# Holding GpSimd's key and value preparation back until the layer norm in front of it has been written

**Trace summary.** How to read it: one execution, slowest core, us unless ns; L and a number is a source line. 1 busy time by engine, 2 the same in 40 slices (tenths; PEclk the granted TensorE clock), 3 DMA queues, 4 the chain that set the end, 5 groups by cost and what they waited for, 6 DMA issues and landing times.

```text
span 1076.2 us, 16996 instructions
## 1 busy us (share of the span) xinstructions
PE 892.1 (83%) x5433; PEld 680.3 (63%) x5434; DVE 556.2 (52%) x1643; ACT 464.3 (43%) x1024; POOL 347.7 (32%) x428
## 2 busy tenths in 40 slices
PE   6989999799999577887777998886997688977784
PEld 5546667655367366666456887666887476764673
DVE  2326667650001487676557777411332788766353
ACT  4755554457553343433314665532333254542221
POOL 4002223127102655326102331273222743101442
PEclk9989999989999798999888999897999598997897
DMA  7423543201946223338300000421111100000123
GB/s 224 113 86 132 184 159 107 64 12 59 340 174 188 72 63 86 85 90 259 73 0 1 1 2 4 139 85 55 54 59 42 46 19 15 2 1 10 48 64 105
DMA packets 91743, 89.44 MB, mean 83 GB/s; under 512 B 9847, under 2 KB 79227, under 8 KB 89211
## 3 DMA queue, kind: packets, MB, share of 16 engines
q1 hardware_dynamic: 80091, 47.63, 15.4%
q0 software_dynamic: 8656, 20.22, 5.9%
q10 hardware_dynamic: 2928, 20.71, 5.0%
HBM read 50.02 MB, written 37.24 MB: 81 GB/s over the span
## 4 chain that ended last, share of the span: by engine, by line
PE 60%; DVE 17%; ACT 7%; POOL 6%; issue 6%; DMA 4%; ACTq 0%; SPq 0%; DVEq 0%; POOLq 0%
PE psum L983 6%; PE psum L1268 6%; PE psum L970 6%; PE psum L1128 6%; PE psum L1043 4%; POOL rows L827 4%; PE psum L999 4%; PE psum L1277 4%; PE psum L1115 3%; PE psum L1020 2%; PE psum L1401 2%; DVE rs L1938 2%; PE psum L1388 2%; PE psum L1103 2%; ACT RH L1474 1%
## 5 line engine op out<-in xcount | busy, mean ns | idle before, releaser
L756 POOL TENSOR_TENSOR PN<-RA,rs_w 128x616 f32<-128x616 f32 x64 | 80.1, 1254 | 212.0 <-DVE rs_w L1939 210.6
L1474 ACT ACTIVATE RH<-psum 128x384 f32<-128x384 f32 (+6 forms) x236 | 102.6, 477 | 75.7 <-PE psum L1115 40.1
L999 PE MATMUL psum<-R,xnT 128*128 128x308 f32 x256 | 81.8, 459 | 9.4 <-DVE RA L1932 6.9
L827 POOL DMA_INDIRECT rows<-XN,to_row x64 | 62.6, 978 | 69.1 <-DVE texp L2109 32.8
L1128 PE MATMUL psum<-RH,R 128*72 128x128 f32 x640 | 84.6, 283 | 0.0
L1938 DVE TENSOR_REDUCE rs<-RA 128x8 f32<-128x616 f32 x64 | 50.4, 787 | 62.7 <-ACT RA L1535 62.7
L970 PE MATMUL psum<-RH,CT 97*128 97x512 f32 (+1 forms) x160 | 75.5, 597 | 4.2 <-ACT RH L1474 1.4
L1128 PEld LDWEIGHTS psum<-RH,R 128*72 128x72 f32 x640 | 77.3, 151 | 0.0
L1268 PE MATMUL psum<-mxT,RH 128*128 128x128 f32 x496 | 71.8, 290 | 6.1 <-DVE RH L2174 2.1
L1474 ACT ACTIVATE R<-psum 128x385 f32<-128x385 f32 (+2 forms) x114 | 59.2, 533 | 29.9 <-PE psum L983 17.6
L983 PE MATMUL psum<-CT,RM 96*128 96x385 f32 (+1 forms) x192 | 69.0, 520 | 1.7 <-ACT nwv L1474 1.7
(11 more groups left out here) (278 smaller groups left out, 1814.4 us busy)
## 6 DMA issues: line engine op xcount, KB each, us to landing
RP<-u SPq DMA_DIRECT2D x32, 576.0 KB, 4.2
u<-RV ACTq DMA_DIRECT2D x10, 1024.0 KB, 4.2
u<-RM ACTq DMA_DIRECT2D x8, 1024.0 KB, 4.0
RW<-in_L_ffn_w_dram SPq DMA_DIRECT2D x16, 256.0 KB, 2.9
R<-in_L_ffn_experts_w_dram SPq DMA_DIRECT2D x16, 256.0 KB, 5.7
rows<-zero_tile POOLq DMA_DIRECT2D x1, 2560.0 KB, 12.9
RV<-rows SPq DMA_DIRECT2D x40, 64.0 KB
outs<-row_out POOLq DMA_DIRECT2D x40, 64.0 KB
```

Of the source, the lines that this page charges most:

```text
L756: g.tensor_tensor(by_key, z, spread(rs, 2, NK), ALU.mult).then_inc(pn_ready, 1)
L827: g.indirect_dma_start(R.rows[:, :], bass.IndirectOffsetOnAxis(ap=to_row[k][:, t:t + 1], axis=0), xn_ids[:, t, :] if R.n == 2 else XN[:, t ...
L999: last = mm(bank[u][:, 0:QW], xnT[b % 2][:, :], T_all[:, b * KW + u * QW:b * KW + (u + 1) * QW], start=True, stop=True)
L1474: return a(o, i, ACT.Copy)
```

**Timings so far.**

| | before |
|---|---|
| median of the timed runs | 1085.25 us |
| the profiled execution's own time | 1077.87 us |
| its span | 1076.2 us |
| TensorE matmul, busy | 892.1 us (83%) |
| VectorE, busy | 556.2 us (52%) |
| ScalarE, busy | 464.3 us (43%) |
| GpSimd, busy | 347.7 us (32%) |
| chain that ended last | PE 60%, DVE 17%, ACT 7%, POOL 6%, issue 6%, DMA 4% |

**Task.**

```python
def _layernorm(x, axis=-1, eps=1e-05):
    m = jnp.mean(x, axis=axis, keepdims=True)
    v = jnp.var(x, axis=axis, keepdims=True)
    return (x - m) / jnp.sqrt(v + eps)
...
x = x + _L1_xattn_ref(_layernorm(x), ctx_768, ...)          # heads of 64
x = x + _L1_ffn_ref(_layernorm(x), w_gate, w_up, w_down)    # norm_all(1), then the gated MLP
x = x + _L2_xattn_ref(_layernorm(x), ctx_768, ...)          # heads of 8
x = x + _L2_ffn_ref(_layernorm(x), ...)                     # norm_all(2), top-2 of 8 experts + shared
x = x + _L3_xattn_ref(_layernorm(x), ctx_768, mask, ...)    # heads of 8
x = x + _L3_ffn_ref(_layernorm(x), ...)
```

**Modification.** Two waits are added to GpSimd's program. Before the head of attention 2 it now also waits for all 16 tiles of `norm_all(1)`; before the head of attention 3 it also waits for all 16 tiles of `norm_all(2)`. Its instructions, their order and every other engine's program stay as they are.

```diff
                 if L.nar_n == 0:
                     pool.wait_ge(y_psum, 2 * NB)
+                    pool.wait_ge(xn_kept, 2 * NB)
                     c.link(g.memset(R1[:, 34 * 512:34 * 512 + VBD_RING * VRING], 0.0))
                     for ring in range(VBD_RING):
                         g.tensor_copy(vbd_near(ring)[:, :, :, 8:9], rowmask[:, :, :].rearrange("p c (j o) -> p c j o", o=1))
                 else:
                     pool.wait_ge(n_o, L.n0)
                     pool.wait_ge(n_s, 2 * L.n0)
+                    pool.wait_ge(xn_kept, 3 * NB)
                 pool.wait_ge(emptied, STAGE_END[f"kv{L.n}"])
                 for b in range(KBD_RING):
                     keys(L, b)
```

**Estimate beforehand.** The prediction took VectorE's norm to bound the kernel where the change acts. Gains of 3.7 us in the first norm and about 1.6 usable in the second summed to 5.3 us, giving 1079.5 us, range 1071 to 1086.

**Outcome.** The kernel now needs 0.86% less time.

The changed kernel takes 1074.45 us (median of 20 runs, 1069.39 to 1083.25) against 1086.86 us (20 runs, 1077.65 to 1089.5). The ratio is 0.9914, with a 95% interval of 0.9887 to 0.994: a gain of 9.4 us, between 6.5 and 12.3. The ratio is not the quotient of the two medians, which lie 12.4 us apart: the single times of the kernel before spread from 1077.65 to 1089.5 us and their median falls near the upper end. The two means, 1085.07 and 1075.69 us, differ by 9.4. The forecast was 1079.5 us, from a gain of 5.3.

What follows compares the result with a forecast made beforehand.

Steps and rivals of the forecast that it cites:

- Both norms are on the path and do the same work; the first loses 3.7 us in its small steps.: First norm on VectorE: small steps fall from 6.00 to the second norm's 2.30 us once GpSimd's key products move, gaining 3.7 us.
- some 0.4 us for each small step: VectorE's norms beside GpSimd's mask products: each small VectorE instruction is held up by some 0.4 us.
- the two engines hold each other up: Both norms: VectorE and GpSimd delay each other where GpSimd's mask products run, some 0.4 us for each small VectorE instruction.
- The second norm gains 1.9 us, of which TensorE can use 1.6, since its first transposes start late.: Second norm's sixteen scalings: 6.49 us fall to the first norm's 4.55, gaining 1.9 us, about 1.6 usable by TensorE.
- The delayed work costs nothing.: GpSimd's 8 us for attention 2 fit before 23.32 us idle; attention 3's keys, 3.58 us, finish before the routing's small steps.
- the feared case, 1087 us: GpSimd's eight delayed microseconds hold up the MLP's first multiplies, the second gain is lost in waits for weights or scatter: 1087 us.
- Everything saved reaches the end.: After both norms: all 5.3 us, 0.5%, lie on the path, since the gated MLP and the routing follow directly.
- the first term: First norm's small steps on VectorE: 6.00 less 2.30, 3.7 us gained.
- the second 1.3 us larger: The forecast's second term, the second norm's scalings: 6.49 less 4.55, 1.9 us gained, about 1.6 usable by TensorE.

**Why the prediction held, and what it undersized.**

**The main cause of the 9.4 us gained is the overlap of GpSimd's preparation with VectorE's layer norms, which the change removes.** Before the change a small VectorE step on 128x16 took 0.58 to 0.66 us beside GpSimd's products and 0.17 us without them; after it every one takes 0.17 to 0.18. The first norm, from the last addition to x to the last scaling, went from 12.40 to 8.34 us. With only the first of the two waits it took 8.35 us and the kernel was 8.0 us faster (interval 4.1 to 11.9). With GpSimd's key products computed three times it took 16.50 us and the kernel was 8.6 us slower (4.4 to 13.0). DMA traffic is not what slows the steps: the 16 DMA engines were as busy beside the slow ones (share 1.01) as beside the fast ones (1.02).

The Trainium skill, "SBUF — State Buffer", section "SBUF: two separate sides", says that VectorE and GpSimd share one pair of ports, which one of them holds for a whole instruction while the other is blocked, and which VectorE wants for instructions with two SBUF inputs (beside a GpSimd instruction that reads SBUF) or in a two-port mode. The trace agrees: a `tensor_scalar` that started at 507.95 us, beside a memset of GpSimd that ran from 506.53 to 508.56, ended at 508.59 after 0.64 us instead of 0.17. That GpSimd is blocked in its turn shows only faintly: its five key products took 3.33 us beside the first norm, as they do alone, and 3.58 us beside the second.

Step by step:

- *Both norms are on the path and do the same work; the first loses 3.7 us in its small steps.* Right. They went from 6.00 to 2.30 us. The forecast put the hold-up at some 0.4 us for each small step: eight of the eleven were held, by 0.41 to 0.49 us, and the other three took 0.17 to 0.23. It also had the two engines hold each other up, and here GpSimd lost nothing. The prediction left out that one of the first norm's scalings was held too: sixteen took 4.55 us and take 4.19 when nothing is beside them. The first norm's gain is 4.06 us.
- *The second norm gains 1.9 us, of which TensorE can use 1.6, since its first transposes start late.* Undersized. The clean pace was taken from the first norm's 4.55 us, which was itself disturbed. The scalings went from 6.49 to 4.19 us, 2.3 us less, TensorE's transposes from 4.17 us (669.04 to 673.21) to 1.97 us, and the first scatter came 2.98 us sooner after the last addition. TensorE used 2.2 of the 2.3 us: the late start of its first transposes cost 0.1 us, not 0.3. Another 0.7 us, which no term of the forecast had, came from the router's products behind the transposes: 4.36 us before, with the clock falling to 0.80 on average, and 3.64 after, at 1.00. The gain seems to need a high TensorE clock just before. In another profile of the unchanged kernel the key projection ran at the low clock, 4.47 us instead of 2.34, GpSimd started behind the norm, and there was no overlap to remove. With the second wait alone the timed runs showed no gain (ratio 1.0018, interval 0.9984 to 1.0051), though its profile had the shorter norm. The windows of the router's products, before and then after (us, busy us and count of each engine, granted clock of TensorE, DMA share, GB/s):

```profile
673.21:677.40 4.19, 4.19 (x33) 4.19 (x33) 0.00 (x0) 0.60 (x1) 0.00 (x0) 0.80 0.12 30
```

```profile
672.97:676.44 3.47, 3.47 (x34) 3.47 (x34) 0.00 (x0) 0.79 (x2) 3.08 (x5) 1.00 0.11 29
```

- *The delayed work costs nothing.* Right. It began 8.5 us behind the last addition to x (519.10 against 510.64), where the forecast had some 8.9. On VectorE two multiplies of the gated MLP lie beside GpSimd's products and take 0.69 us, as before. They read PSUM and one SBUF tensor. GpSimd still had 13.22 us of idle time before its next instruction, and the keys of attention 3 were done at 676.05 us, before the routing's first step at 676.54. So the feared case, 1087 us, did not come.
- *Everything saved reaches the end.* Not all of it, in these profiles. In both profiles of the changed kernel the MLP's first products ran at the low clock, and the first multiply came 5.1 us after the last scaling instead of 3.2. In the profile before, the low clock fell into TensorE's wait and its transposes, which the scalings paced, and cost nothing. Windows of 6 us of TensorE (us, busy, granted clock, DMA share, GB/s), first of the kernel before, then after:

```profile
506.10:512.10 6.00, 1.20 (x9) 0.98 1.01 362
512.10:518.10 6.00, 3.30 (x13) 0.50 1.03 247
518.10:524.10 6.00, 5.31 (x15) 0.95 0.17 26
```

```profile
510.64:516.64 6.00, 2.56 (x15) 0.76 1.02 370
516.64:522.64 6.00, 5.31 (x15) 0.50 1.03 226
522.64:528.64 6.00, 6.00 (x14) 0.89 0.29 40
```

  A clock of 0.50 is 1.2 GHz, 1.00 is 2.4 GHz. In the 6 us ahead of the row at 0.50 TensorE was busy for 1.20 us in the one and 2.56 us in the other, where the clock fell within them. The loss is not the change's own: with only the first wait the MLP started at the high clock (3.3 us), and with only the second wait, so with the first norm as before, it started at the low one (5.1 us).

**The sum.** The forecast was 5.3 us (its 1079.5 us lies 5.75 below the 1085.25 it started from). The profiles show 6.8 us from the first norm to the end: 570.1 and 571.2 us in two profiles of the unchanged kernel, 564.1 and 563.7 in two of the changed one. By place: 2.4 us in the first norm's stretch (4.2 less 1.8 lost to the clock), 2.9 in the second's, and 1.5 in the rest, where nothing was changed and which differs by up to 4.8 us between the profiles of all runs. That the two norms' stretches add up to the forecast's 5.3 is luck: the first term came out 1.3 us smaller, by the clock, and the second 1.3 us larger. The timed gains were 9.4 us (6.5 to 12.3) and, on another chip, 7.3 us (3.5 to 11.1); both intervals hold 6.8, and the first does not hold the forecast's 5.3.

**The part that goes with the clock.** The forecast had no term for TensorE's clock elsewhere in the program, and the executions on record show that it matters. The mean granted clock over the executions was 0.915 for the unchanged kernel on both chips, 0.918 and 0.919 for the changed one, 0.919 with the first wait alone, 0.918 with TensorE's idle gap filled and 0.911 with the key products computed three times. Within the 58 executions of the unchanged kernel that ran beside the experiments, 0.001 more of mean clock went with 0.83 us less time. An estimate with this slope splits the differences of the mean times: the first of the two waits alone gained 7.2 us, of which 3.8 go with the clock and 3.4 do not; both waits, run again, 8.1, of which 3.2 and 4.9; the tripled products lost 8.0, of which 3.5 and 4.5; the filled gap gained 1.7, which is 2.8 with the clock less 1.1. So what is left at equal clock is about what the profiles show in the norms, and the timed gain above it goes with the clock.

**What stays open** is how the norm's length reaches the clock of the rest, and whether it would do so in every run. Filling TensorE's idle gap with products that nobody reads, with the overlap left in, raised the clock to 0.918 too, but gave a time between 5.3 us faster and 1.7 slower: a higher clock alone is not worth the gain of 6.5 us or more. Nor is it shown that the single waits add up: 8.0 us for the first, nothing for the second, in the times, against 4 and 3 us in the traces.

**What to carry to other kernels.**

When GpSimd has slack and VectorE runs a chain of short instructions on the critical path, look for the same VectorE operation at two speeds in the timeline, and put GpSimd's work behind the chain, beside VectorE work that reads PSUM. Take the clean duration from the fastest place where the operation occurs, not from the other disturbed one. And when single executions differ by 1% ahead of the changed code, measure profiles from a milestone just before the change: here the spans said 1.5 us and the stretches behind the milestone said 6.0. Trust the short stretches most: the first norm took 8.34, 8.34 and 8.35 us in the three profiles without the overlap and 11.97 to 12.69 in the four with it as before, while the time from there to the end moved by some us with no cause in the change.

**What the runs showed of the hardware.**

- The hold-up is one-sided. Five key products of GpSimd took 3.33 to 3.34 us alone and 3.33 to 3.58 us beside the norms, while VectorE's instructions beside them took up to 3.9 times as long (0.66 against 0.17 us) and came one for each GpSimd instruction of 0.66 us.
- Not every VectorE instruction is held. Sixteen `bn_aggr` took 1.17 us beside GpSimd's memset and 1.17 us without it.
- The mean granted clock of one and the same kernel on one core went from 0.908 to 0.922, and its time from 1074.64 to 1090.66 us in 35 runs on one chip, the longer times mostly at the lower clocks. The start of the first norm moved between 506.1 and 515.5 us in two profiles of the same code.
